# Cross-attention context part: latents of both halves in one stream, earlier loads, reordered query rounding

## What was changed

The first half now computes 20 pieces, the last four of them those of the second half's first two batches, in its last four steps; the second half starts with them stored and computes 12. The weights of the latents and the first two context tiles are loaded by the last DMA issues of `queries` instead of the first of `contexts`. In a step, GpSimd rounds the next unit's queries ahead of its gathers and not behind them. The product of the queries' remainders takes both key parts (144 columns) and not the rounded one alone (72). The 16 matmuls of a piece are divided over a step as 5, 9 and 2 (the last two ahead of the weighted sum) and not as 6 and 10.

```diff
@@ queries, sync
+                wkvc, cT, w_in, ctx_in = ctx_parts
+                for i in range(2):
+                    sp.dma_start(wkvc[:, 4 * i:4 * i + 4, :], d.wkvc[4 * P * i:4 * P * (i + 1), :]
+                                 .rearrange("(k p) n -> p k n", p=P)).then_inc(w_in[i], 16)
+                    load_context(sp, d, half, cT, ctx_in, first_latents(half) // 2, i)
@@ new functions
+def first_latents(half):
+    return half * SLOTS
+def load_context(sp, d, half, cT, ctx_in, b, i):
+    sp.dma_start(cT[i][:], d.ctxT[b + half * HALF_B].rearrange("(k p) n -> p k n", p=P)[:, :, i * HK:(i + 1) * HK])\
+        .then_inc(ctx_in[i], 16)
@@ contexts
+        done, last = first_latents(half), UNITS + first_latents(1 - half)
...
-                step(u, u // 2, k, False, k < 2, k < 3)
+                step(u, u // 2, k, u + SLOTS < last, k < 2, k < 3)
@@ contexts, sync
-                for i in range(2):
-                    sp.dma_start(wkvc[:, 4 * i:4 * i + 4, :], d.wkvc[4 * P * i:4 * P * (i + 1), :]
-                                 .rearrange("(k p) n -> p k n", p=P)).then_inc(w_in[i], 16)
-                    load(0, i)
...
-                for k in range(SLOTS):
+                for k in range(SLOTS - done):
...
-                with sp.Fori(1, UNITS // SLOTS - 1) as n:
+                with sp.Fori(1, last // SLOTS - 1) as n:
...
+                for i in range(2):
+                    sp.wait_ge(kv_st[i], last * 8)
@@ contexts, gpsimd
                 def step(u, b, k, latents, gathers, follows):
-                    if gathers:
-                        gather(u + 2, b + 1, (k + 2) % SLOTS)
                     if follows:
                         hold(g, s.sc_read, u * 2 + 2, s.spare)
                         prepare(u + 1, b + k % 2, k + 1)
+                    if gathers:
+                        gather(u + 2, b + 1, (k + 2) % SLOTS)
@@ contexts, scalar
-                for w in range(SLOTS):
+                for w in range(done, SLOTS):
                     take_latents(w, w % 2)
@@ contexts, tensor
                         for c in range(CC + 1):
-                            mm = pe.matmul(out[:, 0, :], qs[1][:, c, rows], both[c][:, 0, :], start=False, stop=(c == CC))
+                            mm = pe.matmul(out, qs[1][:, c, rows], both[c], start=False, stop=(c == CC))
...
                     if more:
-                        latents(u + 4, k % 2, range(0, 6))
+                        latents(u + 4, k % 2, range(0, 5))
                     scores(u)
                     if more:
-                        latents(u + 4, k % 2, range(6, 2 * KC))
+                        latents(u + 4, k % 2, range(5, 14))
                     turn_probabilities(u)
...
+                    if more:
+                        latents(u + 4, k % 2, range(14, 2 * KC))
                     weighted(u)
...
-                for w in range(SLOTS):
+                if done:
+                    pe.sem_inc(s.lat_done, done)
+                    for i in range(2):
+                        pe.sem_inc(kv_st[i], done * 8)
+                for i in range(2):
+                    pe.wait_ge(w_in[i], 16)
+                for w in range(done, SLOTS):
                     latents(w, w % 2, range(0, 2 * KC))
```

More of the change, by code:

```diff
@@ L107, in at, with queries @@
     return slice(i, i + 1) if isinstance(i, int) else bass.ds(i, 1)
-def queries(nc, ps, d, half, qa, qr, ident, cst):
+def queries(nc, ps, d, half, qa, qr, ident, cst, ctx_parts):
     with ExitStack() as ctx:
@@ L288, in layernorm_steps, with contexts @@
     v.sem_inc(s.x_free, 1)
-def contexts(nc, ps, d, half, qa, qr, ident, cst):
+def first_latents(half):
[3 more added lines that the diff above has]
+        .then_inc(ctx_in[i], 16)
+def contexts(nc, ps, d, half, qa, qr, ident, ctx_parts):
     with ExitStack() as ctx:
         sb = lambda n, s, t=F32: ctx.enter_context(nc.sbuf_tensor(f"c{half}_{n}", s, t))
-        s = semaphores(nc, ctx, f"c{half}", "w_in0 w_in1 wkr_in seg_in tab_in ctx_in0 ctx_in1 kv_st0 kv_st1 g_in0 g_in1 g_in2 g_in3"
+        s = semaphores(nc, ctx, f"c{half}", "wkr_in seg_in tab_in kv_st0 kv_st1 g_in0 g_in1 g_in2 g_in3"
                        " setup idx_ready col_ready wkr_hi wkr_lo lat_done lat_taken kT_done kT_hi kT_lo tab_taken kr_done kr_free"
@@ L300, in contexts @@
         kvr = (d.kvr0, d.kvr1)
-        w_in, ctx_in, kv_st = (s.w_in0, s.w_in1), (s.ctx_in0, s.ctx_in1), (s.kv_st0, s.kv_st1)
+        wkvc, cT, w_in, ctx_in = ctx_parts
+        kv_st = (s.kv_st0, s.kv_st1)
+        done, last = first_latents(half), UNITS + first_latents(1 - half)
         g_in = (s.g_in0, s.g_in1, s.g_in2, s.g_in3)
-        wkvc = sb("wkvc", [P, KC, KVC])
         wkr = sb("wkr", [P, CC, P])
         wkr2 = pair("wkr2", [P, CC, P])
-        cT = [sb(f"cT{i}", [P, KC, HK]) for i in range(2)]
         row = [sb(f"row{i}", [P, 2, KVR]) for i in range(2)]
@@ L357, in _ @@
             def _(sp):
-                def load(b, i):
-                    sp.dma_start(cT[i][:], d.ctxT[b + half * HALF_B].rearrange("(k p) n -> p k n", p=P)[:, :, i * HK:(i + 1) * HK])\
-                        .then_inc(ctx_in[i], 16)
                 def store(w, k, again):
@@ L386, in _ @@
                 sp.dma_start(wkr[:], d.wkr.rearrange("(k p) n -> p k n", p=P)).then_inc(s.wkr_in, 16)
-                for k in range(SLOTS):
+                for k in range(SLOTS - done):
                     sp.wait_ge(s.lat_done, k + 1)
-                    load(k // 2 + 1, k % 2)
+                    load_context(sp, d, half, cT, ctx_in, k // 2 + 1, k % 2)
                     store(k, k, False)
-                with sp.Fori(1, UNITS // SLOTS - 1) as n:
+                with sp.Fori(1, last // SLOTS - 1) as n:
                     for k in range(SLOTS):
                         sp.wait_ge(s.lat_done, n * SLOTS + k + 1)
-                        load(n * 2 + k // 2 + 1, k % 2)
+                        load_context(sp, d, half, cT, ctx_in, n * 2 + k // 2 + 1, k % 2)
                         store(n * SLOTS + k, k, True)
                 for k in range(SLOTS):
+                    w = last - SLOTS + k
                     if k < 2:
-                        sp.wait_ge(s.lat_done, UNITS - SLOTS + k + 1)
-                        load(HALF_B - 1, k)
-                    store(UNITS - SLOTS + k, k, True)
+                        sp.wait_ge(s.lat_done, w + 1)
+                        load_context(sp, d, half, cT, ctx_in, w // 2 + 1, k)
+                    store(w, k, True)
+                for i in range(2):
+                    sp.wait_ge(kv_st[i], last * 8)
             @block.gpsimd
@@ L523, in _ @@
             def _(act):
-                act.sem_inc(s.lat_taken, 2)
+                act.sem_inc(s.lat_taken, 2 + done)
                 act.sem_inc(s.out_taken, 2)
@@ L581, in latents @@
                     if part.start == 0:
-                        pe.wait_ge(ctx_in[i], (w - i) * 8 + 16)
+                        pe.wait_ge(ctx_in[i], (w - i - done) * 8 + 16)
                         pe.wait_ge(s.lat_taken, w + 1)
@@ L585, in latents @@
                         t, k = n // KC, n % KC
-                        if n in (0, 4) and isinstance(w, int) and w == 0:
-                            pe.wait_ge(w_in[n // 4], 16)
                         mm = pe.matmul(ps[LAT[i]][:, t * KVC:(t + 1) * KVC], cT[i][:, k, t * P:(t + 1) * P], wkvc[:, k, :],
@@ L1878, in program @@
                     cst = named({"rope_q": sb("rope_q", [P, HT])})
+                    ctx_parts = (sb("wkvc", [P, KC, KVC]), [sb(f"cT{i}", [P, KC, HK]) for i in range(2)],
+                                 [nc.alloc_semaphore(f"a{half}_w_in{i}") for i in range(2)],
+                                 [nc.alloc_semaphore(f"a{half}_ctx_in{i}") for i in range(2)])
                     cin = nc.alloc_semaphore(f"a{half}_const_in")
@@ L1885, in _ @@
                             sp.wait_ge(cin, 16)
-                    queries(nc, ps, d, half, qa, qr, ident[:], cst)
-                    contexts(nc, ps, d, half, qa, qr, ident[:], cst)
+                    queries(nc, ps, d, half, qa, qr, ident[:], cst, ctx_parts)
+                    contexts(nc, ps, d, half, qa, qr, ident[:], ctx_parts)
                 merge(nc, ps, d, half, qa)
```

## What the kernel has to compute

```python
kv_c = kv @ W_kvc                  # the latents: 16 batches x 512 keys x 256
q_c = q @ W_dq
q_nope, q_rope = q_c @ W_uq, rope(q_c @ W_qr)       # 16 heads
k_nope, v, k_rope = kv_c @ W_uk, kv_c @ W_uv, rope(kv_c @ W_kr)
scores = (q_nope @ k_nope.T + q_rope @ k_rope.T) / sqrt(128 + 64)
good = (k_ids <= seg_id) & (k_ids >= seg_id - 8)    # 9 keys for each query
attn = softmax(where(good, scores, -1e30))
x = x + (attn @ v) @ W_o
```

## Baseline

| what | value |
|---|---|
| median of three runs | 3734.66 us (3732.05 to 3735.67) |
| profiled execution, its own time | 3733.94 us |
| its span in the profile | 3732.3 us |
| TensorE busy | 3397.2 us, 91% of the span |
| VectorE, ScalarE, GpSimd busy | 58%, 44%, 18% |
| latent matmuls (line 588), both halves | 1024 records, 257.4 us busy |
| granted TensorE clock, mean of the execution | 0.924 of full speed |
| the same from 0 to 466 us, in five slices of 93.3 us | 0.9, 0.9, 0.8, 0.9, 0.5 |

### Profiler output for the unedited kernel

How to read it: one execution, slowest core, us unless ns; L and a number is a source line. 1 busy time by engine, 2 the same in 40 slices (tenths; PEclk the granted TensorE clock), 3 DMA queues, 4 the chain that set the end, 5 groups by cost and what they waited for, 6 DMA issues and landing times.

```text
span 3732.3 us, 58106 instructions
## 1 busy us (share of the span) xinstructions
PE 3397.2 (91%) x18620; PEld 2932.3 (79%) x18620; DVE 2159.4 (58%) x3492; ACT 1626.5 (44%) x2976; POOL 689.1 (18%) x840
## 2 busy tenths in 40 slices
PE   7899797989878699979589999999999999999987
PEld 6788666778756578875378888888889999999876
DVE  3366532536532444422467766777777777777777
ACT  3223222323221113331166665555556666666665
POOL 0144200033300111101123331121111112221211
PEclk9989598989769799959799999999999999999998
DMA  2433032253223322124277767777777788888887
GB/s 99 147 107 108 16 113 99 93 164 102 64 71 100 109 91 75 56 75 147 73 226 230 225 213 223 236 242 241 240 243 250 253 252 260 269 264 273 281 290 253
DMA packets 227075, 641.22 MB, mean 172 GB/s; under 512 B 26192, under 2 KB 77808, under 8 KB 226960
## 3 DMA queue, kind: packets, MB, share of 16 engines
q1 hardware_dynamic: 190592, 524.75, 41.3%
q0 software_dynamic: 34256, 110.81, 12.3%
q10 hardware_dynamic: 2112, 4.19, 0.3%
HBM read 568.30 MB, written 71.45 MB: 171 GB/s over the span
## 4 chain that ended last, share of the span: by engine, by line
PE 43%; DMA 3%; issue 2%; DVE 1%; ACT 1%; POOL 0%; SPq 0%; DVEq 0%; POOLq 0%; ACTq 0%
PE bank L1817 16%; PE bank L1819 9%; PE bank L1832 5%; PE bank L1834 4%; PE bank L1833 4%; DMA raw<-in_e_w 2%; PE bank L1804 2%; PE bank L1837 1%; PE bank L1836 1%; DVE e_gu_lo L1696 0%; ACT e_gu_hi L1754 0%; DMA out<-e_y,e_sidx 0%; DVE e_dn_lo L1696 0%; POOL tmp_slots L1681 0%; ACT e_dn_hi L1754 0%
## 5 line engine op out<-in xcount | busy, mean ns | idle before, releaser
L1817 PE MATMUL bank<-e_xT,e_gu_hi 128*128 128x512 f32 (+8 forms) x3696 | 766.9, 349 | 20.0 <-DVE e_xT L1703 9.1
L1817 PEld LDWEIGHTS bank<-e_xT,e_gu_hi 128*128 128x128 f32 x3696 | 612.1, 189 | 69.0 <-issue 15.1
L1696 DVE TENSOR_TENSOR e_gu_lo<-raw,e_gu_hi 128x1024 fp32r<-128x1024 f32 x468 | 563.9, 1224 | 116.3 <-ACT e_gu_hi L1754 111.9
L1754 ACT ACTIVATE e_gu_hi<-raw 128x1024 fp32r<-128x1024 f32 x468 | 485.2, 1053 | 118.4 <-DMA raw<-in_e_w 81.5
L1819 PEld LDWEIGHTS bank<-e_xT,e_gu_lo 128*128 128x128 f32 x3696 | 480.6, 191 | 14.5
L1819 PE MATMUL bank<-e_xT,e_gu_lo 128*128 128x256 f32 (+8 forms) x3696 | 485.8, 274 | 0.0
L1696 DVE TENSOR_TENSOR e_dn_lo<-raw,e_dn_hi 128x1024 fp32r<-128x1024 f32 x252 | 308.7, 1225 | 92.7 <-ACT e_dn_hi L1754 86.9
L1832 PE MATMUL bank<-e_dn_hi,e_hT 128*128 128x512 f32 x780 | 317.2, 407 | 4.6 <-POOL e_wcol L1661 4.6
L1834 PE MATMUL bank<-e_dn_hi,e_hT 128*128 128x512 f32 x780 | 308.7, 396 | 0.0
L1833 PE MATMUL bank<-e_dn_lo,e_hT 128*128 128x512 f32 x780 | 308.4, 395 | 0.0
L1754 ACT ACTIVATE e_dn_hi<-raw 128x1024 fp32r<-128x1024 f32 x252 | 265.2, 1052 | 31.5 <-DMA raw<-in_e_w 31.5
(11 more groups left out here) (304 smaller groups left out, 5986.8 us busy)
## 6 DMA issues: line engine op xcount, KB each, us to landing
raw<-in_e_w SPq DMA_DIRECT2D x720, 512.0 KB, 4.8
c_cT<-in_ctxT SPq DMA_DIRECT2D x32, 1024.0 KB, 6.0
h_raw<-in_heads_w SPq DMA_DIRECT2D x48, 512.0 KB, 3.8
q_hw<-in_head_w SPq DMA_DIRECT2D x32, 512.0 KB, 3.2
m_raw<-in_wo SPq DMA_DIRECT2D x64, 256.0 KB, 2.7
tmp_kvr<-c_row SPq DMA_DIRECT2D x32, 384.0 KB, 4.3
q_x<-in_x SPq DMA_DIRECT2D x8, 512.0 KB, 3.3
m_wv<-in_head_v SPq DMA_DIRECT2D x32, 128.0 KB, 2.0
```

The lines of the kernel that those rows point to most:

```text
L1696: v.tensor_tensor(w_at(j)[1][:], raw_at(j)[:], w_at(j)[0][:], ALU.subtract).then_inc(s.w_lo, 1)
L1754: act.activation(w_at(j)[0][:], raw_at(j)[:], ACT.Copy).then_inc(s.w_hi, 1)
L1817: pe.matmul(out[:, :, 0:n], w[0][:, k, :], xT[:, k, :, 0:n], start=(k == 0), stop=False)
```

## On the chip

The kernel now needs 2.3% less time.

The changed kernel takes 3649.44 us (median of four runs, 3643.61 to 3651.24), the kernel before 3735.16 us in the same comparison: ratio 0.9767, interval 0.975 to 0.9783, some 86 us less. The forecast was 3695 us, 3676 to 3713.

A forecast was written before the change was run, and what follows sets the result against it. TensorE was taken to bound the context part, with the change acting where it waits: 3734.7 - 8 (first half's start) - 18 (second half's start) - 16 (last four steps) + 3 (wider products, net), about 3695 us, range 3676 to 3713 us.

The forecast's parts named there:

- The filled steps: Steps computing latents, taken at 17.1 us each; moved latents fill part of a short wait; net with wider products 3 us more.
- The wider products: Remainders' products at 144 columns, not 72: up to 0.35 us more a step, 11 us in 32 steps.
- The last four steps of the first half: Steps without latents, at the lower clock, would keep the clock once filled: four times 4.0, 16 us less.
- The start of the second half: With latents already stored, the gather waits only for indices and query rounding; rows turned near 765.5 us, 18 us less.
- The start of the first half: Loads issued in the query part cut 10.35 us of idle before the latents to about 2 us: 8 us less.
- The strongest way to no gain: Low clock in four filled steps (18 us more), wider products costing 11 us, against 26 us saved at starts: about 3738 us.

## Looking back

### Why the prediction was wrong

It had the direction and the places at the starts, and less than half of the size: 40 us forecast, 86 measured. The main cause of what it missed is the granted TensorE clock in the steps that compute latents among their own matmuls (filled steps): these 24 steps, which the forecast left about as long as they were, became 33.6 us shorter, and the clock in them rose from 0.89 and 0.91 to 0.99.

- **The filled steps (forecast: as they were, plus 3 us over all of them; measured: 33.6 us less in 24 steps).** This is the step that failed. The prediction took 17.1 us as what a filled step costs, and let the regrouped latents (5, 9 and 2) only fill part of a short wait, against an extra cost of the wider products; the clock in these steps was no term of its sum. But before the change the granted clock was 0.89 and 0.91 over these steps: nearly every one had a stretch at the lower of the two levels (1.2 and not 2.4 GHz), somewhere from the weighted sum to the next step's latents; where it lay in the weighted sum, its matmuls took 0.41 us and not 0.28. Steps without a dip need 15.6 us after the change. The wider products and the new division of the latents alone, put into the kernel before, took 34.8 us off (3703.04 us) with a clock of 0.99 and 0.98 in the steps; each of the two taken out of the change cost 30 us of its 3649.44, or 25 by the ratios (3679.57 us with the old division of 6 and 10, 3678.86 us with the remainders' products back at 72 columns). Neither is enough: without the two latent matmuls ahead of the weighted sum the clock falls there or soon after, behind a wait of 0.6 to 0.7 us; without the wider products it falls at the scores or behind them, ahead of which TensorE now waits 0.8 us. Not quite all of the gain need be the clock: the one filled step before without a dip took 16.1 us (923.00 to 939.12), with waits of 0.61 and 0.65 us, so up to 0.5 us of a step may be the wait that the moved latents fill.
- **The wider products (forecast: 11 us of cost).** They cost 0.04 us a step, 1.3 us in 32. The forecast took the difference of the durations of overlapping matmuls, 305 less 261 ns, in a stretch at a mixed clock; what counts is the distance between starts: 24 products of a step start within 2.71 us with 144 columns in all and 2.67 us with 72 in half of them. It also counted eight of the twelve products that became wider; the other four are those on the rotary part, which its rows did not show. The Trainium skill, "TensorE: Matmul & The Clock Gate", section "Back-to-back issue gap", says that in a stream of weight loads and matmuls the spacing is set by both; the trace fits that, with a weight load (some 190 ns, overlapping) for every one of these matmuls and almost the same spacing at twice the columns, but no run here separates the two.
- **The last four steps of the first half (forecast: 16 us less; measured: 23.4).** The forecast had the filled steps keep the clock, and this held (1.00 for 0.50). The size failed with the first point, since a filled step takes 15.6 us and not 17.1.
- **The start of the second half (forecast: 18 us less; measured: 22.6).** The gather no longer waits for stored latents, as forecast, and takes 8.3 us. But the indices are ready 9 us earlier after the query part's last matmul (8.7 for 17.7 us), where the forecast had 3: loads of 3 MB no longer stand ahead of the small ones, whose first issue comes 2.3 us after that matmul and not 5.1. With the second half computing its own first four pieces again (no stream), the kernel needs 299.1 us from the first half's end to the second half's first keys matmul, against 307.3 before and 284.7 with it, so 8 us are the loads' and 14 the stream's.
- **The start of the first half (forecast: 8 us less; measured: 11.0).** The latents begin at 139.2 and not at 146.9 us, as forecast; and the four pieces then take 27.9 and not 30.6 us.
- **The strongest way to no gain (the clock stays low in the four newly filled steps).** It did not come: the clock was 1.00 there. With the stream alone taken out the kernel took 3682.0 us, 33 us more.

The sum closes within the spread of the runs: 35 us for the wider products and the new division, which keep the clock in the filled steps, 30 to 33 for the stream, and 19 to 21 for the earlier loads (everything but the stream took 3682.0 us, the wider products and the new division alone 3703.04 us; 11 and 8 us at the two starts by the trace), against 86 measured. GpSimd's order put back as it was left 3645.49 us, no measurable difference. That TensorE's clock follows what TensorE does within a step is shown by the runs; why just these two places need guarding, and what would be enough, is not settled: with 72 columns and the latents divided as 6, 9 and 1 the dip behind the scores was gone, but most steps kept one at the weighted sum or just after it, though the wait ahead of it was only 0.2 to 0.3 us, and the time was 3666.1 us.

### What to carry to other kernels

Where a step is bound by TensorE, look at the granted clock of that stretch before taking its time as work: here a busy loop at 0.89 gave back a tenth of its time (208.3 to 188.7 us) without a matmul less. The same instruction at two durations (0.28 and 0.41 us) in one run of matmuls shows where the clock fell; put dense matmuls that are free to move at that spot, and look again, since moving them can open another, as it did here. Cost an added column by the distance between starts, not by the duration of overlapping matmuls.

### What the runs showed of the hardware

The granted clock fell in a loop in which TensorE was busy 95% of the time (197.0 of 208.3 us) and waited no longer than 1.5 us. The Trainium skill, "TensorE: Matmul & The Clock Gate", section "HAM oscillation", tells of such dips behind long waits for data; no such wait stands in this loop. Nor did the wait just ahead tell whether a dip comes: with the latents divided as 6, 9 and 1 and 72 columns the weighted sum fell to the lower clock behind 0.26 us, and after the change the scores kept the full clock behind 0.8 to 1.0 us. Doubling the columns of half the score products, which looked like added work, took 0.04 us a step, and together with the two latent matmuls moved ahead of the weighted sum it kept the clock at 0.99; alone neither did.
